# Grouping the value products of the second attention: two units behind each other instead of one

### What is the reference?

```python
h = _rmsnorm(x, ln1_w)
qkv = jnp.einsum('bsh,oh->bso', h, wqkv)
q = _apply_rope(q, cos, sin)          # 16 heads of 16
k = _apply_rope(k, cos, sin)          # 4 key heads, each used by 4 heads
scores = jnp.einsum('bqhd,bkhd->bhqk', q, k) * scale
scores = jnp.where(causal[None, None], scores, jnp.finfo(scores.dtype).min)
probs = jax.nn.softmax(scores, axis=-1)
attn = jnp.einsum('bhqk,bkhd->bqhd', probs, v).reshape(B, S, NH * HD)
...
```

### Which lines change?

Value products are issued every second unit, for two units at once. With `TRAIL` 1, the pair issued after slot 8m + 3 is the one that ends with the unit just before the current one. The waits for exponentials and masks are those of the later unit of the pair.

```diff
-TRAIL = 2
+TRAIL = 1
+PV_UNITS2 = 2
...
-            def output(n2, p2, unit):
-
-                c, j = UNITS[unit]
-                a = first_col(c, j)
-                if j == 0:
-
-                    pe.wait_ge(s["OT_copied"], n2 * 2 + c + 2)
-                pe.wait_ge(s["exp_done"], n2 * NU2 + (unit + 1) * GROUP + SCORE_BANKS)
-                if is_diag(c, j):
-                    pe.wait_ge(s["masked"], n2 * (GROUP * ST_N) + (j + 1) * GROUP)
-                for h in range(GROUP):
-                    pe.matmul(O[32 * h:32 * h + 32, a:], V[p2][:, j, :], probs[(unit * GROUP + h) % RING2][:, a:],
-                              start=(j == 0), stop=(j == (c + 1) * 4 - 1)).then_inc(s["pv_done"], 1)
+            def output(n2, p2, last):
+
+                units = range(last + 1 - PV_UNITS2, last + 1)
+                for unit in units:
+                    c, j = UNITS[unit]
+                    if j == 0:
+
+                        pe.wait_ge(s["OT_copied"], n2 * 2 + c + 2)
+                pe.wait_ge(s["exp_done"], n2 * NU2 + (last + 1) * GROUP + SCORE_BANKS)
+                masks = [j for c, j in (UNITS[unit] for unit in units) if is_diag(c, j)]
+                if masks:
+                    pe.wait_ge(s["masked"], n2 * (GROUP * ST_N) + (masks[-1] + 1) * GROUP)
+                for unit in units:
+                    c, j = UNITS[unit]
+                    a = first_col(c, j)
+                    for h in range(GROUP):
+                        pe.matmul(O[32 * h:32 * h + 32, a:], V[p2][:, j, :], probs[(unit * GROUP + h) % RING2][:, a:],
+                                  start=(j == 0), stop=(j == (c + 1) * 4 - 1)).then_inc(s["pv_done"], 1)
...
                     unit = k // GROUP - TRAIL
-                    last_head = k % GROUP == GROUP - 1
+                    last_head = k % GROUP == GROUP - 1 and unit % PV_UNITS2 == PV_UNITS2 - 1
```

### What does the profiler show before the change?

How to read it: one execution, slowest core, us unless ns; L and a number is a source line. 1 busy time by engine, 2 the same in 40 slices (tenths; PEclk the granted TensorE clock), 3 DMA queues, 4 the chain that set the end, 5 groups by cost and what they waited for, 6 DMA issues and landing times. The chain is left out here.

```text
span 2566.6 us, 43445 instructions
## 1 busy us (share of the span) xinstructions
PE 2250.1 (88%) x12472; PEld 1435.8 (56%) x12472; DVE 1703.5 (66%) x4522; ACT 1412.6 (55%) x3180; POOL 1041.1 (41%) x1794
## 2 busy tenths in 40 slices
PE   3999999999999999999983669999999758999990
PEld 2666666666676666666651313333333646888880
DVE  6777773677737677377618868899897484444445
ACT  3666663666636666366525837677677442333333
POOL 0254552544525544255532713333322014555554
PEclk7999999999999999999986869999999868999995
DMA  2011010111101110011103642222220631111115
GB/s 94 18 26 30 20 31 15 30 27 24 27 16 30 30 27 24 12 30 30 31 21 107 246 108 47 47 47 47 51 57 13 216 118 40 53 52 53 50 46 200
DMA packets 187061, 140.60 MB, mean 55 GB/s; under 512 B 137872, under 2 KB 157072, under 8 KB 185680
## 3 DMA queue, kind: packets, MB, share of 16 engines
q1 hardware_dynamic: 177744, 119.14, 16.6%
q0 software_dynamic: 9088, 18.70, 2.4%
HBM read 70.73 MB, written 38.99 MB: 43 GB/s over the span
## 5 line engine op out<-in xcount | busy, mean ns | idle before, releaser
L294 POOL TENSOR_TENSOR a_A<-a_A,a_P 128x512 f32<-128x512 f32 (+3 forms) x320 | 306.8, 959 | 279.0 <-PE a_O L633 268.2
L1249 ACT ACTIVATE b_P<-b_SC 128x512 f32<-128x512 f32 (+3 forms) x768 | 327.7, 494 | 167.5 <-PE b_SC L1339 163.6
L463 ACT ACTIVATE a_P<-a_SC 128x512 f32<-128x512 f32 (+3 forms) x640 | 292.1, 469 | 173.0 <-PE a_SC L616 166.3
L521 DVE CUSTOM_DVE_ANT_0 a_MX<-a_MX,a_causal 128x128 f32<-128x128 f32 (+3 forms) x512 | 248.3, 501 | 152.3 <-PE a_MX L689 146.8
L333 POOL TENSOR_SCALAR_AFFINE_SELECT a_P<-a_P 128x128 f32<-128x128 f32 x448 | 170.0, 385 | 339.3 <-ACT a_P L463 335.5
L615 PE MATMUL a_SC<-a_QR,a_KR 128*128 128x512 f32 (+3 forms) x768 | 296.3, 390 | 7.1 <-DMA a_QS<-a_minusT 4.9
L689 PE MATMUL a_MX<-a_KR,a_QR 128*128 128x512 f32 (+3 forms) x768 | 270.4, 361 | 26.8 <-DVE a_peak L521 23.2
L1185 POOL TENSOR_SCALAR_AFFINE_SELECT b_P<-b_P 128x128 f32<-128x128 f32 x512 | 146.4, 292 | 362.4 <-ACT b_P L1249 352.7
L1375 PE MATMUL b_MX<-b_K,b_Q 96*128 96x512 bf16 (+3 forms) x768 | 251.7, 340 | 38.1 <-DMA b_Q<-stack_rows 23.1
L616 PE MATMUL a_SC<-a_QS,a_KS 65*128 65x512 f32 (+3 forms) x768 | 265.6, 350 | 0.0
L1287 DVE CUSTOM_DVE_ANT_0 b_MX<-b_MX,b_causal 128x128 f32<-128x128 f32 (+3 forms) x512 | 244.4, 502 | 29.9 <-PE b_MX L1375 27.6
(11 more groups left out here) (271 smaller groups left out, 4431.1 us busy)
## 6 DMA issues: line engine op xcount, KB each, us to landing
stack_rows<-p_stk SPq DMA_DIRECT2D x32, 640.0 KB, 3.4
a_inv<-inv_rows SPq DMA_DIRECT2D x128, 128.0 KB, 3.0
a_W<-in_w_pair SPq DMA_DIRECT2D x34, 384.0 KB, 3.7
W<-in_w SPq DMA_DIRECT2D x8, 1024.0 KB, 7.6
c_E<-done_rows SPq DMA_DIRECT2D x8, 1024.0 KB, 6.7
n_x<-in_x SPq DMA_DIRECT2D x4, 1024.0 KB, 9.2
a_fold<-a_total SPq DMA_DIRECT2D x256, 1.0 KB, 1.8
p_x<-in_x SPq DMA_DIRECT2D x4, 1024.0 KB, 9.1
```

The costliest lines, as they stand in the source:

```text
L294: eng.tensor_tensor(acc[h][c][:, a:], acc[h][c][:, a:], buffer(n, h)[:, a:], ALU.add).then_inc(added[h], 1)
L463: act.activation(buffer(n, h)[:, a:], SC[h][:, a:], ACT.Exp, scale=DH1 ** -0.5).then_inc(s["exp_done"], 1)
L521: dve.tensor_tensor_reduce(MX[c % MAX_BANKS1][:, 0:w], MX[c % MAX_BANKS1][:, 0:w], causal[:, BANK - w:], 1.0, 3 * NEG, ALU.add, ALU.max, p ...
L1249: act.activation(probs[k % RING2][:, a:], SC[k % SCORE_BANKS][:, a:], ACT.Exp, scale=DH2 ** -0.5).then_inc(s["exp_done"], 1)
```

### What were the times without the change?

| | |
|---|---|
| median of 3 runs | 2566.16 us (2566.14 to 2569.26) |
| the profiled execution's own time | 2568.37 us |
| its span | 2566.6 us |
| PE busy | 2250.1 us, 88% |
| DVE busy | 1703.5 us, 66% |
| ACT busy | 1412.6 us, 55% |
| POOL busy | 1041.1 us, 41% |
| L1353, value products, x1536 | 163.3 us busy, mean 498 ns |
| L1375, maxima, x768 | 251.7 us busy, idle before 38.1 us |
| L1339, scores, x768 | 241.0 us busy, idle before 5.8 us |

### Faster or slower?

Change in run time: +0.8%.

The changed kernel takes 2590.59 us (median of 4 runs, 2585.53 to 2593.19) against 2566.15 us: the ratio is 1.008, with a 95% interval from 1.0065 to 1.0095. It is slower by 24.4 us, where 6 us less had been forecast.

What follows compares the result with a forecast made beforehand. Neither engine alone fills a step of about 30.1 us; VectorE and TensorE are coupled through three banks of maxima. VectorE's gaps of 1.55 us against nearly 2 gain about 0.4 us a step, 16 x 0.4 = 6 us: 2560 us, range 2549 to 2574.

Steps and rivals of the forecast that it cites:

- the restart: VectorE after a pair of 512-column groups: the restart takes another 0.4 us, on top of TensorE's hold of about 1.85 us.
- the fixed price: TensorE, changing to and from the column-tiled form: 0.15 us, paid six times a step instead of twelve, 0.9 us a step.
- the hold of a pair of 512 columns: TensorE in the second attention: two 512-column groups in a row hold it about 1.85 us.
- the saving: Fewer switches on TensorE: 14 us over 16 steps as an upper bound, counting only where TensorE sets the pace.
- the reserve: Three full banks of maxima between TensorE and VectorE: some 2.0 us of VectorE's work.
- the list of gaps: VectorE: 0.4 and 0.75 us at the two longest pairs, 0.2 us at each of two others, 1.55 us in all.
- The idle time of a step: VectorE in the second attention: gaps of 1.55 us against nearly 2 us, so a step gains about 0.4 us.
- The rest of the idle time: VectorE's idle time in a step outside the places listed: remains unchanged.
- The large gap: VectorE's 1.00 us gap where transposes follow a 512-column group: moving the transposes away should take most of it.
- The rival named: 512-column pairs: banks not full, VectorE and ScalarE dry 1 us more at two pairs a step; 2579 us; slower, chance 0.22.

### Why was the prediction wrong?

**The main cause.** The change made the kernel 24.4 us slower because the products of two units in one slot (a pair), and the restart behind them, take longer than the reductions that VectorE still has outstanding. VectorE, which has 27 us of work in a step of 30, stands idle and cannot make it up. Its idle time in a step rose from 2.86 to 4.80 us, one gap behind each of the six pairs. With every reduction cut to half its columns, in both kernels, the same change costs 3.9 us instead of 24.4 in the medians, and 0.17 us a step instead of 1.55. With every unit on its own, issued as early as the later one of a pair, the kernel takes 2566.27 us and 29.72 us a step, so it is the bunching and not the shorter lag.

**What held.** The prediction put the fixed price of going to the column-tiled products and back at 0.15 us, paid six times a step less, and the hold of a pair of 512 columns at 1.85 us. In the changed kernel it is 1.86 us (1624.79 to 1626.65), against 2 x 1.00 before: 0.14 us saved. "Mode switching requires drain" is how the Trainium skill has it (TensorEngine Tiling (Array Packing), Key Properties), and the trace agrees with that, with these 0.14 us. That the saving becomes time where TensorE sets the pace was not borne out: with every reduction cut to half its columns TensorE was busy throughout a step of 27.94 us with single groups, and pairs still gained nothing (2540.89 against 2536.98 us).

**The step that failed: the reserve, and with it the list of gaps.** "Three full banks are some 2.0 us of VectorE's work" was taken for every pair, so that the prediction listed gaps of 0.4 and 0.75 us at the two longest pairs, 0.2 us at two others and none at the last two, 1.55 us in all. Measured were 4.60 us. By pair, in the changed kernel (us; hold: the time for which the pair held TensorE; outstanding: VectorE's work at its start; restart: from its end to the next reduction; hold and restart less outstanding is the gap, to 0.01 us):

| pair, columns | begun at | hold | outstanding | restart | gap | forecast |
|---|---|---|---|---|---|---|
| 512 and 384 | 1614.46 | 1.64 | 1.47 | 0.59 | 0.76 | 0.2 |
| 256 and 128 | 1619.96 | 0.79 | 1.01 | 0.75 | 0.53 | none |
| 512 and 512 | 1624.79 | 1.86 | 1.58 | 0.64 | 0.93 | 0.4 or 0.75 |
| 512 and 512 | 1630.37 | 1.85 | 1.74 | 0.59 | 0.71 | 0.4 or 0.75 |
| 512 and 384 | 1635.85 | 1.64 | 1.14 | 0.48 | 0.98 | 0.2 |
| 256 and 128 | 1641.00 | 0.79 | 0.63 | 0.53 | 0.69 | none |

The two longest pairs missed by 0.5 us together, the pairs of 512 and 384 columns by 1.3 us, and the short ones, forecast to cost nothing, by 1.2 us. The banks are not all full when a pair starts: 1.74 down to 0.63 us were outstanding, and not 2.0. Nor can durations be added up. A plain reduction of 512 columns has a record of 0.69 us, and three of them are 2.07 us, but the next one starts 0.60 us after it. The idle time of a step was forecast to fall by 0.4 us; it rose by 1.94. The rest of the idle time was to stay as it was, about 1.2 us; outside the six gaps only 0.2 us was left.

**The restart was short too.** The prediction allowed 0.4 us from the end of a pair to the next reduction. A plain reduction starts 0.41 to 0.42 us after its block of maxima does, one that also adds the causal mask 0.52 to 0.53 us, and a block of scores ahead of it adds 0.07 us at 128 columns and 0.22 to 0.23 us at 512. So it took 0.48 to 0.75 us.

**The large gap did not go away, it moved.** The 1.00 us where the transposes of the output followed a group of products did vanish, as forecast, and the pair that now stands four slots ahead of those transposes has one of 0.93 us.

**The rival named was on the right side and too small.** It had the right reason, banks that are not full when a pair starts, with VectorE and ScalarE both dry for 1 us more at two pairs a step, 0.8 us net. Its own terms, 2 x 1 us less the 0.9 us of switches, give 1.1 us and about 2584 us, and not the 2579 us written. It was VectorE, at all six pairs, for 1.55 us net. ScalarE also stands idle during a pair, but TensorE then hardly waits for it: 2.6 us from 1590 to 1770 us, against 25.9 before. With two banks of scores and four of maxima instead of three and three, pairs were not slower than single groups (2604.76 against 2610.52 us).

**What stays open.** No run gave the maxima a fourth bank without taking one from the scores, so that a deeper reserve alone would win the loss back is argued from the timeline and not shown. Putting one block of maxima between the two units did not help (2596.42 us), though 2560 to 2572 us had been expected; as it also pays the saved switches again, it is not shown how much the unbroken hold costs by itself. With every reduction cut to half its columns the saved switches should have gained 8 to 14 us, and what takes that gain is only seen in part, in waits of TensorE for single reductions.

### What carries over to other kernels?

Where a shared in-order engine feeds two others through a few banks each, and one of them is busy for nine tenths of the time, the spacing of the work can matter more than its sum: here 0.84 us of switches were saved in a step, and it became 1.55 us longer. Before bunching, compare how long the bunch holds the feeding engine, plus the restart, with what is outstanding at the moment it starts, read from start to start in the timeline and not added up from durations. "After 4× TensorE speedup, PSUM copy may become bottleneck", says the Trainium skill of such tiled products (TensorEngine Tiling (Array Packing), PSUM Bottleneck); here it was the reductions of other blocks that bound, at 27 us of a 30 us step.

### What did the runs show of the hardware?

In the changed kernel a plain reduction of 512 columns from PSUM is followed by the next one 0.60 us later (1635.78 to 1636.38) though its record is 0.69 us long; for one of 256 columns that also adds the causal mask it is 0.34 us (1635.44 to 1635.78) against 0.42. Those with the mask have a second record of 0.14 us that reads the accumulator, and it lies entirely beside the next reduction where one is ready. An unbroken run of column-tiled products between blocks of the full width costs TensorE a fixed 0.14 to 0.15 us at a granted clock of 1.00. Single groups hold it 0.36, 0.57, 0.79 and 1.00 us at 128, 256, 384 and 512 columns, pairs 0.79 us instead of 0.93 (256 and 128), 1.64 instead of 1.79 (512 and 384) and 1.86 instead of 2.00. As the products are float32 between bf16 blocks, the change of type is not told apart from that of the tiling.
